# Emptying six PSUM banks in the second and third group of the next head: a two-layer graph kernel

## The chip, the cores and the metric

One core of a Trainium2 chip. The time is device microseconds (us) of one execution, lower is better. The engines are TensorE (PE, its weight loads are shown apart as PEld), VectorE (DVE), ScalarE (ACT), GpSimd (POOL) and SyncE (SP), which issues the transfers.

## The reference

A block of two graph layers on 2048 nodes with 512 features, each behind a layer norm and a ReLU and with a residual around it. The first layer is attention with 16 heads of width 32, masked by a 0/1 adjacency; the second is a quantised graph product.

```python
h = jnp.maximum(_layernorm(x), 0.0)
seq = (h @ W_seq).reshape(N, H, DH)                  # N = 2048, H = 16, DH = 32
scores = leaky_relu(score1[:, :, None] + score2[:, None, :], 0.2)
scores = scores + (1.0 - adj)[None] * -65500.0
hidden = einsum('hij,jhd->ihd', softmax(scores), seq).reshape(N, 512)
x = x + elu(hidden @ W_out + b_out)
h = jnp.maximum(_layernorm(x), 0.0)
...
x = x + matmul(adj / sf, support_q / delta) * sf * delta
```

## The kernel before, in words

The program has three stages: the projections, scores and the transposed adjacency (to about 90 us of the span), the 16 heads (to about 480 us), and the output projection with the whole second layer (the rest). The change touches the second stage alone.

**What a head computes.** The exponential of a leaky ReLU of a sum is one of two products, by the sign of the sum. So a head needs a 0/1 mask (sign of the sum, and adjacency) of 2048 keys by 2048 rows, and products of mask and adjacency with prepared value columns. The keys are 16 tiles of 128, taken in 4 **groups** of 4 tiles (`UG`, `JG`); the rows are 16 tiles too, and accumulate over all four groups.

**TensorE.** A head's 16 row tiles lie in `NB` = 6 PSUM banks, three tiles to a bank (`QB`), one in the last. For each group TensorE goes over banks 0 to 5, and for each row tile and key tile issues a product with the mask (line 1105) and one with the adjacency (line 1109): 2 x 16 x 4 = 128 matmuls for a group, 512 for a head. The heads take turns on the 8 physical banks (`acc_bank`: bank number 6h + b, modulo 8), so head h finds two banks free, and its banks 2, 3, 4 and 5 are the ones that head h-1 used as its 0, 1, 2 and 3. In a head's first group TensorE waits before each bank for the count `evac_done` (line 1099); before each group it waits for `masks_ready`. In the last group it signals each full bank by `bank_full`, and the sixth by `mask_free`.

**VectorE and ScalarE.** Each key tile of a mask is compared in one instruction of 128x2048, on ScalarE (line 540) or on VectorE (`own_masks`, line 835). ScalarE makes 3 of a group's 4 tiles, but 2 in the fourth group of an even head (`ACT_OF`). When the four are there, VectorE cuts them with the adjacency in one instruction (`adjacency`, line 843), which raises `masks_ready`. The masks have two slots (`SLOTS`), so mask making can run ahead of TensorE by more than a head.

VectorE also empties the banks (`evacuate(h, b)`, line 853: a reduction that adds the high and low halves and raises `evac_done`; it waits for `bank_full`, for the sixth bank for `mask_free`), closes a head (`combine`, lines 866 to 873) and prepares the next value columns (`stage_values`, lines 887 to 893, after the head's first `adjacency`). Its instructions run in the order in which the program's loop over heads and groups (lines 904 to 935) writes them: in group g of head h the own masks, perhaps two evacuations of head h-1, the `adjacency`, perhaps one more evacuation; after the fourth group `combine(h - 1)`. Some heads have a little extra there (after heads 1, 2, 3, 5 and 13). After head 15 its own banks are emptied as they fill, and stage three begins.

**Names in the text.** (h, g) is group g (counted from 0) of head h; b0 to b5 are the six banks of a head; "adjacency (15, 0)" is the instruction of line 843 for head 15's first group. The change's "second and third group" are g = 1 and g = 2.

Of the kernel before, what the change touches and what calls it, by code (L numbers as in the profile page):

```python
# [34 lines left out]
def gat_block_kernel(nc, x, adj, w_seq, a1, a2, w_out, b_out, adj_sf, w_l1, wgt_alpha, act_alpha, act_alpha2, out):  # L35
# [56 lines left out]
    with ExitStack() as ctx:  # L92
# [101 lines left out]
        def acc_bank(h, b):  # L194
            return bank[(NB * h + b) % 8]

        def acc_tiles(b):
            return range(QB * b, min(QB * (b + 1), NT))
# [455 lines left out]
        def _(dve):  # L654
# [36 lines left out]
            def quantise_weights():  # L691

                dve.wait_ge(w1_scale_ready, 1)
                dve.tensor_scalar(wstage, wstage, pc("w1_nmean"), pc("w1_scale"), ALU.add, ALU.mult).then_inc(w1_chain, 1)
                dve.wait_ge(w1_chain, 1)
                dve.tensor_scalar(wstage, wstage, -WGT_LEVELS, WGT_LEVELS, ALU.max, ALU.min).then_inc(w1_chain, 1)
                dve.wait_ge(w1_chain, 2)
                dve.tensor_scalar(wqflat, wstage, MAGIC, -MAGIC, ALU.add, ALU.add).then_inc(wq_ready, 1)
# [105 lines left out]
            def wout_peak():  # L804

                dve.wait_ge(wout_in, 16)
                dve.tensor_reduce(pc("wo_part"), wstage3, AX_XY, ALU.max, apply_absolute_value=True).then_inc(wo_part_ready, 1)

            def wout_scales():

                dve.wait_ge(wo_max_ready, 1)
                link(dve.tensor_scalar(pc("wo_c"), pc("wo_max"), 1e-30, None, ALU.max))
                link(dve.reciprocal(pc("wo_r"), pc("wo_c")))
                dve.tensor_scalar(pc("z_back"), pc("wo_c"), pc("v_bound"), DEN_TOP / (V_TOP * W_TOP), ALU.mult, ALU.mult)
                dve.tensor_scalar(pc("wo_scale"), pc("wo_r"), W_TOP, None, ALU.mult).then_inc(zback_ready, 1)

            def wout_low():
                dve.wait_ge(wo_high, 1)
                dve.wait_ge(zback_ready, 1)
                dve.scalar_tensor_tensor(wout16[:, :, 1, :], wstage3, pc("wo_scale"), wout16[:, :, 0, :], ALU.mult, ALU.subtract  # L820
                                         ).then_inc(wo_ready, 1)

            def layer2_scales():

                dve.wait_ge(params_ready, 1)
                dve.wait_ge(empty_in, 16)
                link(dve.tensor_scalar(fscale[:], empty[:], -1.0, 1.0, ALU.mult, ALU.add))
                dve.tensor_scalar(fscale[:], fscale[:], pc("out_scale"), None, ALU.mult)
                dve.wait_ge(brow_in, 16)
                dve.tensor_scalar(brow[:], brow[:], -1.0, None, ALU.add)  # L830

            def own_masks(h, g):

                for key in dve_tiles(h, g):
                    dve.tensor_scalar(masks8[:, h % SLOTS, key, :], s1row[:, h % SLOTS, :], negs[:, key, h:h + 1],  # L835
                                      float(ONE8), ALU.is_ge, ALU.mult).then_inc(masks_made, 1)

            def adjacency(h, g):

                tiles = slice(g * JG, (g + 1) * JG)  # L840
                dve.wait_ge(masks_made, dve_count(h, g))
                dve.wait_ge(act_masks, act_count(h, g))
                dve.tensor_tensor(masksw[:, h % SLOTS, tiles], masksw[:, h % SLOTS, tiles], adjTw[:, tiles],  # L843
                                  ALU.bitwise_and).then_inc(masks_ready, 1)

            def evacuate(h, b):

                if b < NB - 1:
                    dve.wait_ge(bank_full, h * (NB - 1) + b + 1)
                else:  # L850
                    dve.wait_ge(mask_free, (h + 1) * UG)
                tiles = acc_tiles(b)
                dve.tensor_reduce(sums[:, h % 2, tiles.start:tiles.stop].rearrange("p q a c -> p (q a) c"),  # L853
                                  acc_bank(h, b)[:, 0:len(tiles) * HC].rearrange("p (k l c) -> p k c l", k=len(tiles) * 2, l=2),
                                  AX_X, ALU.add).then_inc(evac_done, 1)
# [3 lines left out]
            def combine(h, tiles):  # L859

                combines[0] += 1
                n = combines[0]
                count = tiles.stop - tiles.start
                part = sums[:, h % 2, tiles]
                dve.wait_ge(evac_done, 8 + h * NB + -(-tiles.stop // QB))
                dve.tensor_tensor(part, part, uvals[:, tiles, h, :].unsqueeze(3).to_broadcast([P, count, 2, C]), ALU.mult  # L866
                                  ).then_inc(comb_mul, 1)
                dve.wait_ge(comb_mul, n)
                dve.tensor_tensor(comb[:, tiles], part[:, :, 0, :], part[:, :, 1, :], ALU.add).then_inc(comb_add, 1)
                dve.wait_ge(comb_add, n)  # L870
                dve.reciprocal(rden[:, tiles], comb[:, tiles, DH]).then_inc(rden_done, 1)
                dve.wait_ge(rden_done, n)
                dve.tensor_tensor(seqh[:, tiles, h, 0:DH], comb[:, tiles, 0:DH],  # L873
                                  rden[:, tiles].unsqueeze(2).to_broadcast([P, count, DH]), ALU.mult).then_inc(r_free, 1)
# [3 lines left out]
            def stage_values(h, tiles):  # L878

                if h >= 2:  # L880
                    dve.wait_ge(mask_free, (h - 1) * UG)
                links_staged[0] += 1
                n = links_staged[0]
                part = vtmp[:, h % 2, :, tiles]
                count = tiles.stop - tiles.start
                for a in range(2):
                    ins = dve.tensor_tensor(part[:, a], seqh[:, tiles, h, :],  # L887
                                            expab[:, a, tiles, h].unsqueeze(2).to_broadcast([P, count, C]), ALU.mult)
                ins.then_inc(scaled, 1)
                dve.wait_ge(scaled, n)  # L890
                dve.tensor_copy(values[:, h % 2, :, 0, tiles], part).then_inc(high_ready, 1)
                dve.wait_ge(high_ready, n)
                ins = dve.tensor_tensor(values[:, h % 2, :, 1, tiles], part, values[:, h % 2, :, 0, tiles], ALU.subtract)  # L893
                if tiles.stop == NT:
                    ins.then_inc(staged, 1)
                else:
                    ins.then_inc(staged_most, 1)
# [4 lines left out]
            for h in range(H):  # L902
                dve.wait_ge(s1row_in[h % SLOTS], 16 * (h // SLOTS + 1))
                for g in range(UG):
                    if h >= SLOTS:
                        dve.wait_ge(mask_free, (h - SLOTS) * UG + g + 1)
                    elif h:
                        dve.wait_ge(adj_deg, NP)
                    own_masks(h, g)
                    if h == 0 and g == 0:  # L910
                        dve.wait_ge(adjT_lo, NP)
                        dve.wait_ge(adjT_hi, NP)
                    if h and g >= 2:
                        for b in (3 * g - 6, 3 * g - 5):
                            evacuate(h - 1, b)
                    adjacency(h, g)
                    if h and g >= 2:
                        evacuate(h - 1, 3 * g - 4)
                    if h == 0 and g == 0:
                        dve.wait_ge(seqp_ready, NT)  # L920
                        dve.wait_ge(seq_done, NT)
                        stage_values(0, slice(MOST, NT))
                    if h and g == 0:
                        stage_values(h, slice(0, NT))
                if h:
                    combine(h - 1, slice(0, NT))
                if h == 1:
                    wout_peak()
                if h == 2:
                    layer2_scales()  # L930
                if h == 3:
                    wout_scales()
                if h == 5:
                    wout_low()
                if h == 13:
                    quantise_weights()
# [275 lines left out]
```

## Time and profile before

| what | value |
|---|---|
| median of 3 runs | 622.81 us (620.95 to 624.12) |
| the profiled execution, its own time | 620.84 us |
| its span, first to last instruction | 619.0 us |
| PE, PEld busy | 567.2 us (92%), 473.5 us (76%) |
| DVE busy | 528.5 us (85%) |
| ACT busy | 484.3 us (78%) |
| POOL busy | 87.9 us (14%) |
| mean granted clock of TensorE | 0.983 |

Times in the text count from the span's start. A matmul's row shows 0.19 to 0.22 us, but a new one starts every 0.03 to 0.06 us, since they overlap. A VectorE row that the next instruction does not depend on is overlapped by it too, at its end, so a start-to-start distance can be a little shorter than the duration shown. "[1.18 <-DVE sums L853]" behind a row says that the engine stood idle for 1.18 us before it and that the instruction of line 853 ended that.

### The profile page before, as it was taken

The numbers are of one execution on the slowest core, as the hardware profiler recorded it, in microseconds if no ns is written. First come the engines' busy times: TensorE is split into PE (matmuls) and PEld (weight loads), VectorE is DVE, ScalarE is ACT, GpSimd is POOL, SyncE is SP. The second block draws the span as 40 slices with busy tenths as digits, with TensorE's granted clock in tenths as the row PEclk, the third lists the DMA queues.
The fourth block names the chain that finished last, engine by engine and source line by source line (L and its number), as shares of the span: only waits on it lengthen the run. The fifth ranks groups of instructions, "written<-read, shape, count | busy, mean of one in ns | idle before, by whom it ended". The sixth has DMA issues, their size and how long they took to land.

```text
span 619.0 us, 21047 instructions
## 1 busy us (share of the span) xinstructions
PE 567.2 (92%) x9526; PEld 473.5 (76%) x9526; DVE 528.5 (85%) x651; ACT 484.3 (78%) x378; POOL 87.9 (14%) x159
## 2 busy tenths in 40 slices
PE   2899979797999998999999999998899789899997
PEld 2476549797999997999999999998899344444443
DVE  4779798999999999999999999999994589994321
ACT  2789999999999999999999989989400578875000
POOL 2553060000000000000004000000000455531000
PEclk9799999898999999999999999999999899999999
DMA  8877571020110221110120220110043000000312
GB/s 312 365 279 295 185 222 69 5 71 10 62 71 2 71 87 54 71 71 2 71 71 2 71 71 2 71 71 3 2 146 131 0 1 1 2 2 2 119 70 84
DMA packets 16377, 51.04 MB, mean 82 GB/s; under 512 B 5152, under 2 KB 5408, under 8 KB 13216
## 3 DMA queue, kind: packets, MB, share of 16 engines
q1 hardware_dynamic: 15904, 49.70, 21.8%
q8 instruction: 75, 1.23, 0.9%
q14 instruction: 14, 0.11, 0.1%
q10 hardware_dynamic: 384, 0.00, 0.0%
HBM read 45.36 MB, written 4.33 MB: 80 GB/s over the span
## 4 chain that ended last, share of the span: by engine, by line
ACT 42%; PE 27%; DVE 22%; issue 7%; POOL 1%; DMA 1%; DVEq 0%; ACTq 0%; POOLq 0%
ACT region L540 39%; PE bank L1122 9%; PE bank L1018 6%; DVE region L843 4%; PE bank L1105 4%; DVE region L835 4%; PE bank L1109 2%; DVE region L950 2%; DVE vparts L982 2%; DVE lnst L952 2%; DVE region L962 2%; DVE sums L853 1%; PE bank L1040 1%; PE bank L1028 1%; DMA region<-in_L_gnn_W_seq 1%
## 5 line engine op out<-in xcount | busy, mean ns | idle before, releaser
L1105 PE MATMUL bank<-vparts,region 128*128 128x132 f16 x4096 | 367.8, 222 | 22.4 <-DVE sums L853 19.3
L1105 PEld LDWEIGHTS bank<-vparts,region 128*128 128x128 fp8e4 x4096 | 364.4, 97 | 25.7 <-issue 25.1
L1109 PE MATMUL bank<-vparts,adjT 128*128 128x66 f16 x4096 | 367.2, 193 | 0.2 <-issue 0.2
L1109 PEld LDWEIGHTS bank<-vparts,adjT 128*128 128x128 fp8e4 x4096 | 363.7, 98 | 0.0
L540 ACT ACTIVATE region<-s1row,sharps 128x2048 fp8e4<-128x2048 f32 x181 | 343.7, 1996 | 4.8 <-DMA s1row<-s_rows 4.8
L843 DVE TENSOR_TENSOR region<-region,adjT 128x2048 uint32<-128x2048 uint32 x64 | 146.4, 2288 | 5.1 <-ACT region L540 3.8
L835 DVE TENSOR_SCALAR region<-s1row,negs 128x2048 uint8<-128x2048 f32 x75 | 95.0, 1280 | 0.0
L1122 PE MATMUL bank<-region,adjT 128*128 128x512 f16 x256 | 56.1, 379 | 0.0
L853 DVE TENSOR_REDUCE sums<-bank 128x198 f32<-128x396 f32 x96 | 46.9, 517 | 8.5 <-PE bank L1109 8.5
L1122 PEld LDWEIGHTS bank<-region,adjT 128*128 128x128 fp8e4 x256 | 25.1, 98 | 30.2
L1173 PE MATMUL bank<-wout,region 128*128 128x512 f16 x192 | 45.0, 385 | 0.0
L987 DVE SCALAR_TENSOR_TENSOR s1row<-bank,fscale,region 128x512 f32<-128x512 f32 x16 | 11.7, 749 | 35.1 <-PE bank L1122 35.1
L612 ACT ACTIVATE vparts<-seqh 128x512 f16<-128x512 f32 x16 | 9.9, 622 | 38.6 <-DVE seqh L873 38.6
L455 POOL TENSOR_TENSOR vparts<-seqh,vparts 128x512 f16<-128x512 f32 x16 | 18.2, 1139 | 145.7 <-ACT vparts L612 145.7
L1173 PEld LDWEIGHTS bank<-wout,region 128*128 128x128 f16 x192 | 18.8, 99 | 22.2 <-issue 1.3
L638 ACT ACTIVATE region<-bank 128x1024 f16<-128x1024 f16 x16 | 16.4, 1023 | 14.1 <-PE bank L1150 14.1
L1018 PE MATMUL bank<-region,vtmp 128*128 128x512 f16 x96 | 24.0, 404 | 2.0 <-DVE vtmp L713 2.0
L887 DVE TENSOR_TENSOR vtmp<-seqh,expab 128x528 f32<-128x528 f32 (+2 forms) x34 | 21.4, 670 | 0.2 <-DVE uvals L774 0.2
L1018 PE MATMUL bank<-region,sums 128*128 128x512 f16 x96 | 21.5, 379 | 0.0
L866 DVE TENSOR_TENSOR sums<-sums,uvals 128x1056 f32<-128x1056 f32 (+2 forms) x17 | 20.8, 1224 | 0.6
L441 POOL PARTITION_ALL_REDUCE par<-par x1 | 0.5, 542 | 146.1 <-ACT wq L579 146.1
L893 DVE TENSOR_TENSOR vparts<-vtmp,vparts 128x1056 f16<-128x1056 f32 (+2 forms) x17 | 20.3, 1193 | 0.6
(139 smaller groups left out, 525.1 us busy)
## 6 DMA issues: line engine op xcount, KB each, us to landing
region<-in_adj SPq DMA_DIRECT2D x8, 2048.0 KB, 9.3
s1row<-s_rows SPq DMA_DIRECT2D x16, 1024.0 KB, 4.8
s1row<-in_x SPq DMA_DIRECT2D x4, 1024.0 KB, 7.0
region<-in_x SPq DMA_DIRECT2D x4, 1024.0 KB, 9.7
out_x<-s1row SPq DMA_DIRECT2D x16, 256.0 KB, 2.0
region<-in_L_gnn_W_seq SPq DMA_DIRECT2D x1, 1024.0 KB, 5.6
vparts<-in_L_gnn_W_out SPq DMA_DIRECT2D x1, 1024.0 KB, 11.4
vparts<-in_L_gnn_weight SPq DMA_DIRECT2D x1, 1024.0 KB, 5.9
```

Source lines behind the costliest of these rows:

```text
L540: act.activation(masks[:, h % SLOTS, key, :], s1row[:, h % SLOTS, :], ACT.Sigmoid, bias=sharps[:, key, h:h + 1], scale=SHARP, saturate=Fal ...
L835: dve.tensor_scalar(masks8[:, h % SLOTS, key, :], s1row[:, h % SLOTS, :], negs[:, key, h:h + 1], float(ONE8), ALU.is_ge, ALU.mult).then_in ...
L843: dve.tensor_tensor(masksw[:, h % SLOTS, tiles], masksw[:, h % SLOTS, tiles], adjTw[:, tiles], ALU.bitwise_and).then_inc(masks_ready, 1)
L853: dve.tensor_reduce(sums[:, h % 2, tiles.start:tiles.stop].rearrange("p q a c -> p (q a) c"), acc_bank(h, b)[:, 0:len(tiles) * HC].rearran ...
L866: dve.tensor_tensor(part, part, uvals[:, tiles, h, :].unsqueeze(3).to_broadcast([P, count, 2, C]), ALU.mult).then_inc(comb_mul, 1)
L887: ins = dve.tensor_tensor(part[:, a], seqh[:, tiles, h, :], expab[:, a, tiles, h].unsqueeze(2).to_broadcast([P, count, C]), ALU.mult)
L893: ins = dve.tensor_tensor(values[:, h % 2, :, 1, tiles], part, values[:, h % 2, :, 0, tiles], ALU.subtract)
L1018: ins = pe.matmul(bank[2 + u % 2][:], hT(u)[:, a, c, :], wseq16[:, c, b, 0:D], start=c == 0 and n == 0, stop=c == KC - 1 and n == 2)
L1105: pe.matmul(acc_bank(head, b)[:, q * HC:(q + 1) * HC], masks[:, head % SLOTS, key, tile], vparts[:, head % 2, key, :], start=key == 0 and ...
L1109: ins = pe.matmul(acc_bank(head, b)[:, q * HC + 2 * C:(q + 1) * HC], adjT8[:, key, tile], vparts[:, head % 2, key, 2 * C:HC], start=False, ...
L1122: ins = pe.matmul(bank[t % 8][:], adjT8[:, jt, t * P:(t + 1) * P], supq[:, jt, :], start=jt == 0, stop=jt == NT - 1)
L1173: ins = pe.matmul(bank[2 + u % 2][:], hidT[:, u % 2, a, c, :], wout16[:, c, b, :], start=c == 0 and n == 0, stop=c == KC - 1 and n == 2)
```

## The change

The six evacuations of head h-1 move by one group within head h: b0 and b1 from group 2 to group 1 (between own masks and adjacency), b2 from behind adjacency (h, 2) to behind (h, 1), b3 and b4 from group 3 to group 2, b5 from behind adjacency (h, 3) to behind (h, 2). Their own order and all waits are the same.

```diff
-                    if h and g >= 2:
-                        for b in (3 * g - 6, 3 * g - 5):
+                    if h and g in (1, 2):
+                        for b in (3 * g - 3, 3 * g - 2):
                             evacuate(h - 1, b)
                     adjacency(h, g)
-                    if h and g >= 2:
-                        evacuate(h - 1, 3 * g - 4)
+                    if h and g in (1, 2):
+                        evacuate(h - 1, 3 * g - 1)
```

Only VectorE's order changes. It is shown at head 1, groups 1 to 3 and the start of `combine` (L835 own mask, L843 adjacency, L853 evacuation of head 0's banks, L866 the first step of combine). The rows from group 1's own mask on, which comes just ahead of them, are:

```order
 L835 TENSOR_SCALAR region<-s1row,negs 128x2048
-L843 TENSOR_TENSOR region<-region,adjT 128x2048
-L835 TENSOR_SCALAR region<-s1row,negs 128x2048
-L853 TENSOR_REDUCE sums<-bank 128x198 x2
-L843 TENSOR_TENSOR region<-region,adjT 128x2048
-L853 TENSOR_REDUCE sums<-bank 128x198
-L835 TENSOR_SCALAR region<-s1row,negs 128x2048
-L853 TENSOR_REDUCE sums<-bank 128x198 x2
-L843 TENSOR_TENSOR region<-region,adjT 128x2048
-L853 TENSOR_REDUCE sums<-bank 128x66
```

The same place in the changed program:

```order
+L853 TENSOR_REDUCE sums<-bank 128x198 x2
+L843 TENSOR_TENSOR region<-region,adjT 128x2048
+L853 TENSOR_REDUCE sums<-bank 128x198
+L835 TENSOR_SCALAR region<-s1row,negs 128x2048
+L853 TENSOR_REDUCE sums<-bank 128x198 x2
+L843 TENSOR_TENSOR region<-region,adjT 128x2048
+L853 TENSOR_REDUCE sums<-bank 128x66
+L835 TENSOR_SCALAR region<-s1row,negs 128x2048
+L843 TENSOR_TENSOR region<-region,adjT 128x2048
 L866 TENSOR_TENSOR sums<-sums,uvals 128x1056
```

Ahead of b3 (the first of the second "x2") there is now one adjacency and one own mask less; b5, the 128x66 row, now stands ahead of an own mask, and combine directly behind an adjacency. Every later head moves in the same way; the order of TensorE, ScalarE, GpSimd and SyncE does not change.

## Rows read from the trace of the kernel before

**Rows 1.** The page, share of the span by engine, and the chain that ended last:
```profile
PE 567.2 (92%) x9526; PEld 473.5 (76%) x9526; DVE 528.5 (85%) x651; ACT 484.3 (78%) x378; POOL 87.9 (14%) x159
...
ACT 42%; PE 27%; DVE 22%; issue 7%; POOL 1%; DMA 1%; DVEq 0%; ACTq 0%; POOLq 0%
```
**Rows 2.** Waits, 100 to 480 us for PE, 85 to 480 us for DVE (total us, times, longest):
```profile
PE bank L1105 <- DVE sums L853: 19.3, 15, 2.7
...
DVE sums L853 <- PE bank L1109: 8.5, 3, 7.5
DVE region L843 <- ACT region L540: 3.8, 3, 2.2
```
**Rows 3.** Windows: us, busy us (instructions) of each engine, granted clock, DMA share, GB/s:
```profile
440.00:466.00 26.00, 26.00 (x589) 25.89 (x587) 25.62 (x27) 0.64 (x1) 0.00 (x0) 1.00 0.34 114
```
**Rows 4.** Timeline of DVE in head 8, to adjacency (9, 0) (start us, us, what):
```profile
277.54 2.29 DVE L843 TENSOR_TENSOR region<-region,adjT 128x2048 uint32<-128x2048 uint32 x1
...
283.03 1.28 DVE L835 TENSOR_SCALAR region<-s1row,negs 128x2048 uint8<-128x2048 f32 x1
284.34 2.29 DVE L843 TENSOR_TENSOR region<-region,adjT 128x2048 uint32<-128x2048 uint32 x1
286.55 1.28 DVE L835 TENSOR_SCALAR region<-s1row,negs 128x2048 uint8<-128x2048 f32 x1
287.75 1.04 DVE L853 TENSOR_REDUCE sums<-bank 128x198 f32<-128x396 f32 x2
288.70 2.28 DVE L843 TENSOR_TENSOR region<-region,adjT 128x2048 uint32<-128x2048 uint32 x1
290.90 0.56 DVE L853 TENSOR_REDUCE sums<-bank 128x198 f32<-128x396 f32 x1
291.38 2.47 DVE L835 TENSOR_SCALAR region<-s1row,negs 128x2048 uint8<-128x2048 f32 x2
293.77 1.04 DVE L853 TENSOR_REDUCE sums<-bank 128x198 f32<-128x396 f32 x2
...
296.93 0.28 DVE L853 TENSOR_REDUCE sums<-bank 128x66 f32<-128x132 f32 x1
297.25 1.26 DVE L866 TENSOR_TENSOR sums<-sums,uvals 128x1056 f32<-128x1056 f32 x1
...
301.50 2.29 DVE L843 TENSOR_TENSOR region<-region,adjT 128x2048 uint32<-128x2048 uint32 x1
```
**Rows 5.** Timeline of PE, the one pause of head 8's first group:
```profile
294.48 0.22 PE L1105 MATMUL bank<-vparts,region 128*128 128x132 f16 x1 [1.18 <-DVE sums L853]
```
**Rows 6.** Timeline of DVE at the end of the heads:
```profile
445.44 2.29 DVE L843 TENSOR_TENSOR region<-region,adjT 128x2048 uint32<-128x2048 uint32 x1
...
460.47 1.04 DVE L853 TENSOR_REDUCE sums<-bank 128x198 f32<-128x396 f32 x2
461.43 2.28 DVE L843 TENSOR_TENSOR region<-region,adjT 128x2048 uint32<-128x2048 uint32 x1
...
474.47 0.57 DVE L853 TENSOR_REDUCE sums<-bank 128x198 f32<-128x396 f32 x1 [7.51 <-PE bank L1109]
```
**Rows 7.** Timeline of PE: first matmul of (7, 3), of (15, 1), a late start, the last:
```profile
282.18 0.22 PE L1105 MATMUL bank<-vparts,region 128*128 128x132 f16 x1
...
461.54 0.22 PE L1105 MATMUL bank<-vparts,region 128*128 128x132 f16 x1
...
467.44 0.19 PE L1109 MATMUL bank<-vparts,adjT 128*128 128x66 f16 x1 [0.20 <-issue]
...
478.84 0.19 PE L1109 MATMUL bank<-vparts,adjT 128*128 128x66 f16 x1
```
**Rows 8.** Timeline of DVE in head 1, adjacency (1, 3), b5 and combine:
```profile
124.91 2.29 DVE L843 TENSOR_TENSOR region<-region,adjT 128x2048 uint32<-128x2048 uint32 x1 [0.76 <-ACT region L540]
127.11 0.29 DVE L853 TENSOR_REDUCE sums<-bank 128x66 f32<-128x132 f32 x1
127.44 1.26 DVE L866 TENSOR_TENSOR sums<-sums,uvals 128x1056 f32<-128x1056 f32 x1
```
**Rows 9.** Windows behind (2, 0) and within (14, 0) (columns as Rows 3):
```profile
151.00:158.00 7.00, 7.00 (x127) 7.00 (x125) 6.83 (x11) 7.00 (x5) 0.00 (x0) 0.76 0.43 152
...
430.00:438.00 8.00, 3.79 (x79) 3.39 (x76) 8.00 (x9) 8.00 (x5) 0.00 (x0) 1.00 0.00 1
```

## The prediction, as put on record

> **What bounds the kernel now.** I read first the page's busy shares and its chain [rows 1]. They point in different directions: PE is busiest (92%), the chain names ACT for 42%. Neither settles who sets the end of the 16 heads, so I read the waits there [rows 2]. VectorE waited for ScalarE three times only, 3.8 us in all, and ScalarE cannot be the limit after that, whatever share the chain gives it. VectorE waited for TensorE 8.5 us, and 7.51 of that is one wait after its last head's masks [rows 6]. TensorE waited 15 times, 19.3 us, always for an evacuation (line 853), never in that time for a mask. A window late in the heads [rows 3] shows what is left: VectorE busy 25.62 of 26.00 us with no wait, TensorE 26.00. The reader is to see two streams side by side: VectorE's never stops, and TensorE's stops only where VectorE empties a bank late.
>
> How late is seen in head 8. b3 of head 7 is the first instruction of the row at 293.77, about 0.56 us long, so done at 294.33 [rows 4]; TensorE's matmul into head 8's last bank starts at 294.48 [rows 5]. TensorE itself needs 26.00/589 = 0.0441 us a matmul [rows 3], 5.65 us for a group of 128 and 22.6 us for a head, while VectorE takes 23.96 us from adjacency (8, 0) to (9, 0) and, with one own mask of 1.20 less, 22.76 us in an odd head [rows 4]. So VectorE's stream paces the heads, and TensorE hangs behind it by a fixed distance: from a head's first adjacency to b3. For head 15: adjacency (15, 0) starts at 445.44, b3 at 460.47, 15.03 us later [rows 6]; b3 ends at 461.03, TensorE does the one tile of bank 5 (0.35 us) and starts (15, 1) at 461.54 [rows 7], so 0.16 us go for the release. Then three groups follow, to 479.03 (478.84 + 0.19, rows 7), 15.3 us after the last adjacency ended (461.43 + 2.29, rows 6) where one group, 5.65, would do. The distance is what the change acts on.
>
> **The change part by part.** It adds and removes no instruction and no transfer. Each start-to-start distance below is from head 8 [rows 4].
>
> 1. b3 comes nearer to the head's start. Before: adjacency and value columns 5.49, own mask 1.31 (the adjacency behind it waits for its end), adjacency 2.21, own mask 1.20, two evacuations 0.95, adjacency 2.20, one evacuation 0.48, own mask 1.20: 15.04, as in head 15 (head 8 itself has two own masks there). After: 5.49 + 1.20 + 0.95 + 2.20 + 0.48 + 1.20 = 11.52. **Term 1: -3.51 us.** It counts once, not per head: TensorE can go no faster than VectorE's heads, it only follows at a shorter distance.
>
> 2. VectorE's own stream. Today combine waits for b5 just ahead of it: 0.32 us from start to start (296.93 to 297.25) for an instruction of 0.28. Moved, b5 stands ahead of an own mask that does not depend on it; no row shows that pair, but independent pairs overlap by 0.08 (an own mask of 1.28 in 1.20, an evacuation of 0.56 in 0.48), so I take 0.20: 0.12 saved in each of heads 2 to 14, 13 x 0.12 = 1.56. In head 1 adjacency (1, 3) had to wait for ScalarE and starts at 124.91 either way, and combine follows it 0.33 earlier [rows 8]. The adjacency of group 3 now stands behind its own mask and costs 0.11 more, and that of group 1 as much less. **Term 2: -1.9 us** on adjacency (15, 0). Its bounds are 0 (the pair behaves as today) and -2.2 (0.02 more a head).
>
> 3. Masks become ready later within a head. By the same distances adjacency (h, 1) starts 7.64 after (h, 0) instead of 6.80, (h, 2) 12.47 instead of 11.16, (h, 3) some 0.2 later. TensorE starts (h, 1) at 11.52 + 0.56 + 0.16 + 0.35 = 12.59; its mask is ready at 7.64 + 2.29 = 9.93: cover of 2.7 us, and 3.5 or more in the next two groups. At the next head's start the cover is 12.59 + 3 x 5.65 - 22.76 - 2.29 = 4.5, or 3.3 after an even head. After the heads with extra work it is smaller, but TensorE then stops for b0 to b3 anyway, which sets its place anew. **Term 3: 0.**
>
> 4. Waiting for banks. An evacuation that comes a group earlier can find its bank not full; behind it all of VectorE would stand. b1 is now reached 5.49 + 1.20 + 0.48 = 7.17 after adjacency (h, 0) starts. Its bank is full 6 of 16 tiles (2.12 us) into the preceding head's last group: 12.59 + 2 x 5.65 + 2.12 = 26.01 after that head's first adjacency, which is 3.3 or 2.1 in this head's count. Slack of 4 to 5 us. **Term 4: 0.**
>
> 5. The late start at 467.44 [rows 7] is TensorE without a releaser while the residual input is being loaded. It may move or vanish; I leave it, with a bound of -0.4.
>
> Stage three starts when head 15's banks fill, on idle engines (VectorE has waited 7.51 us, rows 6), so it moves as a whole. **Sum: -3.5 - 1.9 = -5.4 us.** The profiled execution took 620.84 us (span 619.0 and 1.84 around it), so its like would take 615.4. That execution lies 2.0 below the median of the three runs (622.81). All four together have a median of 621.9; I set the forecast against it: 616.5 us, 0.87% less. I take 0.5%, about 3.1 us, as the least that a measurement of this kernel can tell from no change.
>
> Inside the heads TensorE still pauses, since the sum of its pauses is what VectorE's heads are longer: by my steps for b3 in nearly every head, and for b2 and b0 in some.
>
> **The rivals.**
>
> *A. Only VectorE's work counts.* If the end of the heads were tied to VectorE's last masks, a shorter distance of TensorE would give nothing, and the time would fall by term 2 at most: 620.0 to 621.9. The Trainium skill's "Perfetto Trace Analysis" (Identifying the Most-Contended Engine) has one optimise the engine of highest occupancy, judging TensorE by its weight loads; by the rows that is DVE (85% against 76%, rows 1), and no work leaves it. For it: no wait stops VectorE before 466 us. Against it: TensorE ends 15.3 us after the last adjacency ended, and the next VectorE instruction waits for exactly that. Chance 0.10.
>
> *B. VectorE held at a bank, slower.* Today's (7, 3) starts at 282.18 [rows 7], so bank 1 is full at 284.30. Against today's TensorE the moved b1 of head 8 would be reached at 277.54 + 7.17 = 284.71: slack of 0.4 us only. The 4 us of item 4 are there only if TensorE really catches up. If it does not, a wait of w in each of heads 2 to 15 costs 14w against -5.4: the gain is gone at w = 0.4, and from w = 0.61 the kernel is over 0.5% slower; w = 0.8 gives 621.9 - 5.4 + 11.2 = 627.7. Against it: such a lock would not hold itself. From b1 the round through adjacency, b2, own mask, b3, the last tile, two groups and two banks is 0.48 + 2.20 + 0.48 + 1.20 + 0.56 + 0.16 + 0.35 + 11.30 + 2.12 = 18.9 us, under a head's 22.7, so each head wins slack back. Chance 0.07.
>
> *C. TensorE's clock.* Behind head 2's first group, in which TensorE stopped for evacuations, the granted clock was 0.76 over 7.00 us, so part of it ran at the lower level, and 127 matmuls took 1.4 us more than at 0.0441 each. Around the stops of head 14, where TensorE was busy for only 3.79 of 8 us, it stayed 1.00 [rows 9]. The change makes pauses shorter and more frequent. "Perfetto Trace Analysis" (Matmul Optimizations) asks for matmuls back to back because the engine scales with its use. Inside the heads a loss is absorbed, since b3 sets TensorE's place anew; in head 15 it would count: one such loss leaves -4.0 (617.9), one in each of its four groups about 0 (621.9). Chance 0.11, split evenly over that stretch.
>
> That the change does not do what it says I exclude: the evacuations keep their order, so each count TensorE waits for means the same bank.
>
> **How the numbers follow.** My forecast gets 0.72. Faster by over 0.5%: all but 0.02 of that, and half of C: 0.76. Within 0.5%: A, the rest of C and the 0.02: 0.17. Slower: B, 0.07. The range: at the low end 616.5 less 0.3 (term 2's bound), 0.4 (item 5) and 1.8 for where the runs fall (three runs spread over 3.2 us); that is 614.0. At the high end, term 2 at 0 gives 618.4, C 617.9 to 621.9, A from 620.0: 620.8 leaves out B, part of A and of C, together under 0.2.
>
> **What would show it.** VectorE without a wait before its last head's end, adjacency (15, 0) near 443.5, b3 of head 14 about 11.5 us behind it (now 15.0), TensorE's last matmul near 473.4, VectorE's long wait about 7.51 - 3.5 = 4.0 us, and TensorE's waits for line 853 in more and shorter pieces, some 14 to 16 us in all. I am wrong if VectorE waits for PE inside heads 2 to 14 (B), if TensorE's waits move to line 843 (item 3), if the clock falls in head 15 (C), or if the last matmul stays near 477 to 479 (A).

## The result, and the profile after

The changed kernel takes 617.05 us (median of 6 runs, 615.52 to 617.22) against 622.52 us for the kernel before (6 runs, 620.95 to 624.12): a ratio of 0.9907, 95% interval 0.9886 to 0.9928. Its profiled execution took 616.97 us, span 615.2.

The waits inside the heads, over the stretches of [rows 2] (total us, times, longest; rows whose work lies in stage three are left out):

```profile
PE bank L1105 <- DVE sums L853: 9.0, 20, 0.5
PE bank L1105 <- issue: 5.4, 4, 2.4
...
PE bank L1109 <- issue: 0.9, 1, 0.9
...
```
```profile
DVE sums L853 <- PE bank L1109: 5.8, 3, 4.8
DVE region L843 <- ACT region L540: 4.4, 3, 2.2
...
```

TensorE's waits for evacuations fell from 19.3 us in 15 pieces to 9.0 in 20, none above 0.5. VectorE still waits for TensorE three times only, after its last head: the change did not stop it at a bank. New are 5.4 us that the profile can't name a releaser for ("issue"), ahead of the first matmuls of heads 2, 3, 6 and 14.

The timeline of VectorE: adjacency (1, 3), which answers to [rows 8], and head 15, which answers to [rows 6]:

```profile
125.09 2.29 DVE L843 TENSOR_TENSOR region<-region,adjT 128x2048 uint32<-128x2048 uint32 x1 [0.89 <-ACT region L540]
...
443.65 2.29 DVE L843 TENSOR_TENSOR region<-region,adjT 128x2048 uint32<-128x2048 uint32 x1
...
449.14 1.28 DVE L835 TENSOR_SCALAR region<-s1row,negs 128x2048 uint8<-128x2048 f32 x1
450.33 1.04 DVE L853 TENSOR_REDUCE sums<-bank 128x198 f32<-128x396 f32 x2
451.29 2.28 DVE L843 TENSOR_TENSOR region<-region,adjT 128x2048 uint32<-128x2048 uint32 x1
453.49 0.56 DVE L853 TENSOR_REDUCE sums<-bank 128x198 f32<-128x396 f32 x1
453.97 1.27 DVE L835 TENSOR_SCALAR region<-s1row,negs 128x2048 uint8<-128x2048 f32 x1
455.16 1.04 DVE L853 TENSOR_REDUCE sums<-bank 128x198 f32<-128x396 f32 x2
456.12 2.28 DVE L843 TENSOR_TENSOR region<-region,adjT 128x2048 uint32<-128x2048 uint32 x1
458.32 0.28 DVE L853 TENSOR_REDUCE sums<-bank 128x66 f32<-128x132 f32 x1
458.52 1.27 DVE L835 TENSOR_SCALAR region<-s1row,negs 128x2048 uint8<-128x2048 f32 x1
459.83 2.29 DVE L843 TENSOR_TENSOR region<-region,adjT 128x2048 uint32<-128x2048 uint32 x1
462.04 1.25 DVE L866 TENSOR_TENSOR sums<-sums,uvals 128x1056 f32<-128x1056 f32 x1
...
469.87 0.57 DVE L853 TENSOR_REDUCE sums<-bank 128x198 f32<-128x396 f32 x1 [4.82 <-PE bank L1109]
```

b3 starts 455.16 - 443.65 = 11.51 behind adjacency (15, 0) (15.03 before), and adjacency (15, 0) itself comes 1.79 earlier. Part of what lies ahead of that has nothing to do with the change: VectorE waits for ScalarE at adjacency (1, 3) in both executions, at 124.91 before and 125.09 now. From there to adjacency (15, 0) VectorE took 320.53 us before and takes 318.56 now, 1.97 less. b5 and the own mask behind it start 0.20 apart (458.32, 458.52).

TensorE's timeline, answering to [rows 7]: the first matmul of (14, 0), the first of (15, 1), the late start, the last of the heads:

```profile
425.49 0.22 PE L1105 MATMUL bank<-vparts,region 128*128 128x132 f16 x1 [2.39 <-issue]
...
456.22 0.22 PE L1105 MATMUL bank<-vparts,region 128*128 128x132 f16 x1
...
462.82 0.19 PE L1109 MATMUL bank<-vparts,adjT 128*128 128x66 f16 x1 [0.91 <-issue]
...
474.23 0.19 PE L1109 MATMUL bank<-vparts,adjT 128*128 128x66 f16 x1
```

(15, 1) starts 461.54 - 456.22 = 5.32 us earlier. The late start that was 0.20 us is now 0.91 and takes 0.7 of that back, so the heads end 4.61 earlier. From there to the end of the span the profiled execution of before took 140.2 us and this one 140.9; in the profiled executions of the experiments below it lies between 139.3 and 141.1 in all but two, so 0.7 is within what such executions differ by. The single pair of executions thus shows -3.9 us, the medians -5.5, by the ratio -4.5 to -7.1 us; the traces account for 4.6 to 4.8 at the end of the heads, and the rest of the medians' difference is not placed.

### The profile page after: what moved, and what is told of

It reads as the page before. It is cut to its first block, busy times and chain, and to the rows that moved or that the text cites. A ratio compares the mean times of both kernels' runs of the same rounds, so it can differ in the third digit from the quotient of the medians.

```text
span 615.2 us, 21047 instructions
## 1 busy us (share of the span) xinstructions
PE 568.4 (92%) x9526; PEld 473.4 (77%) x9526; DVE 526.7 (86%) x651; ACT 483.9 (79%) x378; POOL 87.0 (14%) x159
## 4 chain that ended last, share of the span: by engine, by line
ACT 36%; DVE 29%; PE 22%; issue 7%; DMA 3%; POOL 1%; DVEq 0%; ACTq 0%; POOLq 0%
ACT region L540 34%; DVE region L843 9%; PE bank L1122 9%; DVE region L835 5%; PE bank L1018 5%; DVE sums L853 2%; DMA region<-in_adj 2%; DVE vparts L982 2%; PE bank L1105 2%; DVE region L950 2%; DVE lnst L952 1%; DVE region L962 1%; DVE sums L866 1%; PE bank L1173 1%; DVE vtmp L887 1%
## 5 line engine op out<-in xcount | busy, mean ns | idle before, releaser
L843 DVE TENSOR_TENSOR region<-region,adjT 128x2048 uint32<-128x2048 uint32 x64 | 146.3, 2286 | 5.7 <-ACT region L540 4.4
L835 DVE TENSOR_SCALAR region<-s1row,negs 128x2048 uint8<-128x2048 f32 x75 | 94.9, 1277 | 0.0
L853 DVE TENSOR_REDUCE sums<-bank 128x198 f32<-128x396 f32 x96 | 46.7, 514 | 5.8 <-PE bank L1109 5.8
L1173 PE MATMUL bank<-wout,region 128*128 128x512 f16 x192 | 46.5, 394 | 0.0
L866 DVE TENSOR_TENSOR sums<-sums,uvals 128x1056 f32<-128x1056 f32 (+2 forms) x17 | 20.7, 1218 | 0.1
```

What stands on the lines that cost most here:

```text
L1173: ins = pe.matmul(bank[2 + u % 2][:], hidT[:, u % 2, a, c, :], wout16[:, c, b, :], start=c == 0 and n == 0, stop=c == KC - 1 and n == 2)
```

## The experiments

Times are ratios to the kernel before, run on the same chip beside each experiment. The edits are given against the change (where an edit adds a line, TensorE's lines 1105 and 1109 appear as 1106 and 1110 in its rows). First, whether the distance counts once, whatever came ahead.

**Head 15 alone.** The first of the two groups is 1 in head 15 and 2 elsewhere.

```diff
-                    if h and g in (1, 2):
-                        for b in (3 * g - 3, 3 * g - 2):
+                    first = 1 if h == H - 1 else 2
+                    if h and g in (first, first + 1):
+                        for b in (3 * (g - first), 3 * (g - first) + 1):
...
```

> The evacuations are moved in head 15 alone (those of head 14), everywhere else they stand as before. Term 1 read literally (the distance from adjacency (15, 0) to b3 counts once, whatever came ahead): TensorE's last matmul 3.5 us earlier than before, time -3.5, about 619.0. Its rival: the distance is only room that TensorE must first use up. It starts (15, 0) at 455.73 in the trace of before and cannot be at the last bank before 455.73 + 15 x 0.353 = 461.03, where it is at 461.18 now: then the time moves by -0.15 only, about 622.4, ratio 1.000. A saving shared out over the heads would give -5.4/15 = -0.4.

Measured: ratio 0.9996 (0.9975 to 1.0016), no gain. VectorE's timeline at the moved b0 and b1:

```profile
454.21 0.57 DVE L853 TENSOR_REDUCE sums<-bank 128x198 f32<-128x396 f32 x1 [0.37 <-PE bank L1110]
455.27 0.57 DVE L853 TENSOR_REDUCE sums<-bank 128x198 f32<-128x396 f32 x1 [0.49 <-PE bank L1110]
```

The literal reading of term 1 is out. TensorE came into head 15 no earlier than before, and even stopped VectorE for 0.9 us: rival B's mechanism, in a head where TensorE had not caught up. The stop had a second cause. In this execution TensorE's clock had also fallen inside head 14:

```profile
439.00:447.00 8.00, 6.94 (x130) 6.97 (x131) 7.86 (x10) 3.23 (x2) 0.00 (x0) 0.79 0.01 2
```

So (15, 0) started 9.23 us behind the adjacency's end instead of 8.01, and the 1.2 us used up the slack of 0.4 that the prediction gives for a TensorE that has not caught up. With the last four heads (below), head 12 meets a TensorE at the usual 8.0, and VectorE does not wait there. The missing gain does not hang on it: the ratio is that of twelve runs.

**All heads but the last.** The same lines with `first = 1 if h < H - 1 else 2`.

> The evacuations are moved in heads 1 to 14 and stand as before in head 15. By the prediction's steps b3 of head 14 is again 15.0 us behind adjacency (15, 0), so term 1 is gone and term 2 stays: -1.9 us against before, about 620.6, ratio 0.997, with TensorE's last matmul 3.5 us later than in the change. If each head gave its own share, 14/15 of the whole would stay: -5.1, about 617.4.

Measured: 0.9943 (0.9919 to 0.9967), -3.5 us within -2.1 to -5.0. The expected 0.997 lies just outside, and so does the ratio of about 0.992 that a saving shared out over the heads would give, so the time does not decide. The trace does:

```profile
444.75 2.29 DVE L843 TENSOR_TENSOR region<-region,adjT 128x2048 uint32<-128x2048 uint32 x1
...
459.79 1.04 DVE L853 TENSOR_REDUCE sums<-bank 128x198 f32<-128x396 f32 x2
```
```profile
460.85 0.22 PE L1106 MATMUL bank<-vparts,region 128*128 128x132 f16 x1
```

b3 of head 14 is again 15.04 behind adjacency (15, 0), and (15, 1) starts 16.10 behind it, as before (461.54 - 445.44), where the change has 12.57: the whole of term 1 is gone. From adjacency (1, 3) at 126.19 to the last matmul of the heads at 477.79 it took 351.60 us, against 353.93 before: 2.3 less, 2.0 of it in VectorE's stream. What of the 3.5 us lies beyond that is not placed. Term 1 needs the last head, and the first run says it needs those ahead too.

**The last four heads.** `first = 1 if h >= H - 4 else 2`.

> The evacuations are moved in heads 12 to 15 only. After the run with head 15 alone (no gain, and VectorE waiting for banks there) the theory is: the shorter distance is room that TensorE must use up, at most what its pauses are in the heads where it is moved. In before TensorE's delays are 1.4 us in head 12, 0.1 in head 13 and 5.1 in head 14 (against 3.5 us of room), so four heads suffice for all of term 1, and term 2 gives 3 x 0.12 = 0.4: -3.9 against before, about 618.7, ratio 0.994. b1 of head 11 is reached 0.4 us after its bank is full, so VectorE does not wait. If every head gave a share, 4/15 of the change's gain would show: -1.4, ratio 0.998. If what failed in head 15 alone (VectorE stopped at a bank, nothing won) held for any number of heads, the ratio would be 1.000.

Measured: 0.9943 (0.9922 to 0.9964), as expected. Adjacency (14, 0) and TensorE's start of head 14:

```profile
422.56 2.29 DVE L843 TENSOR_TENSOR region<-region,adjT 128x2048 uint32<-128x2048 uint32 x1
```
```profile
428.23 0.22 PE L1106 MATMUL bank<-vparts,region 128*128 128x132 f16 x1 [0.23 <-issue]
```

TensorE started heads 12, 13, 14 and 15 at 8.0, 6.8, 3.4 and 3.4 us behind their first adjacency's end (before: 8.0, 8.0, 4.2, 8.0): the room was used up in three heads, mostly ahead of head 14, where VectorE's extra work lets TensorE come near. The gain does not add up per head.

**b5 alone put back** behind adjacency (h, 3), ahead of combine.

```diff
                     adjacency(h, g)
-                    if h and g in (1, 2):
-                        evacuate(h - 1, 3 * g - 1)
+                    for b in ((), (2,), (), (5,))[g]:
+                        if h:
+                            evacuate(h - 1, b)
```

> The change with b5 alone put back behind adjacency (h, 3), directly ahead of combine, which then waits for its end again. Term 2 is undone, term 1 stays: 0.12 us more a head and 0.33 in head 1, +1.9 against the change and -3.5 against before, about 619.0, ratio 0.9944. If the wait ahead of combine costs nothing (term 2 at its bound of 0), the time is the change's, ratio 0.991.

Measured: 0.9936 (0.9915 to 0.9957). The expected 0.9944 lies inside, 0.991 just outside; the intervals of this run and of the change overlap, so here too the trace decides:

```profile
126.05 2.29 DVE L843 TENSOR_TENSOR region<-region,adjT 128x2048 uint32<-128x2048 uint32 x1 [1.09 <-ACT region L540]
...
446.62 2.29 DVE L843 TENSOR_TENSOR region<-region,adjT 128x2048 uint32<-128x2048 uint32 x1
```

From adjacency (1, 3) to adjacency (15, 0) VectorE took 320.57 us, as before the change (320.53), against 318.56 with b5 moved: the wait ahead of combine costs 2.0 us. Term 2 stands.

**One group earlier still.** b0 to b5 in groups 0 and 1: `((0, 1), (3, 4), (), ())[g]` ahead of the adjacency, `((2,), (5,), (), ())[g]` behind it.

> All six evacuations one group earlier still: b0 and b1 ahead of adjacency (h, 0), b2 behind it, b3 and b4 ahead of (h, 1), b5 behind it. This is rival B made real: VectorE reaches b0 and b1 before TensorE has filled them. From adjacency (h, 0) on: TensorE starts head h 6.1 behind it (value columns staged, with b2 ahead of them), three groups 16.96, bank 1 full after 2.12, release 0.12, the evacuation 0.48: 25.8 us a head where VectorE's work is 22.7 or 23.8. Expected: VectorE waits for PE in every head, some 29 us in all, and the time is about +23 against before, 645. If each head wins slack back (the prediction's argument against B, if it held here too), VectorE does not wait in most heads and the time is within 3 us of the change.

Measured: 668.54 us, ratio 1.0722 (1.0667 to 1.0778), worse than the 645 expected. VectorE waited for PE 45.8 us in 28 pieces. VectorE at head 8's b0 and b1, and TensorE's window in that head's first group:

```profile
302.06 0.57 DVE L853 TENSOR_REDUCE sums<-bank 128x198 f32<-128x396 f32 x1 [4.01 <-PE bank L1110]
303.12 0.57 DVE L853 TENSOR_REDUCE sums<-bank 128x198 f32<-128x396 f32 x1 [0.49 <-PE bank L1110]
```
```profile
309.50:316.50 7.00, 6.75 (x121) 6.78 (x122) 6.97 (x8) 7.00 (x5) 0.00 (x0) 0.76 0.01 2
```

From one head's b0 to the next's it is 27.3 us (302.06 to 329.38), not 25.8. The mechanism is rival B's; what my expectation left out is that TensorE, having paused over 3 us ahead of every head, ran the first group at a granted clock of 0.76, 7.1 us instead of 5.65. So moving further in this direction is where the change turns into a loss.

**Four banks in group 1.** `((), (0, 1, 2, 3), (4,), ())[g]` ahead of the adjacency, `((), (), (5,), ())[g]` behind it.

> From the change: b0 to b3 all ahead of adjacency (h, 1), b4 ahead of (h, 2), b5 behind it. b3 is then reached 5.49 + 1.20 + 3 x 0.48 = 8.13 behind adjacency (h, 0), and its bank is full 4.1 at the latest. TensorE no longer waits for banks in a head's first group, only for the value columns, from which it starts 5.67 behind adjacency (h, 0) (3.38 behind its end, as the profile of the change shows in most heads). So (15, 1) starts 11.3 behind it instead of 12.6: -1.3 us against the change, about 615.8, ratio to before 0.989. If TensorE were still held by something else (the distance is not what sets the end), the time is the change's, 0.991; if adjacency (h, 1), now 0.96 later, starves it, there are waits for line 843 in group 1 and nothing is won.

Measured: 0.9885 (0.9860 to 0.9910), against 0.9907 for the change: a difference that the two intervals do not settle. The trace settles the mechanism. In most heads up to 13 TensorE starts group 1 about 11.3 behind the first adjacency, as expected. Then VectorE has its three extra instructions, and (14, 0) starts so:

```profile
425.61 0.27 PE L1106 MATMUL bank<-vparts,region 128*128 128x132 f16 x1 [3.65 <-DVE vparts L893]
```
```profile
425.70:433.70 8.00, 8.00 (x127) 8.00 (x127) 8.00 (x9) 8.00 (x6) 0.00 (x0) 0.67 0.01 3
```

Behind a pause of 3.65 us the granted clock is 0.67 over 8 us, one group takes 8.12 us instead of 5.65, and TensorE starts (15, 1) at 456.35, still 12.6 behind adjacency (15, 0) instead of 11.3. The 1.3 us of shorter distance was there and was not made up in time. This row also names what TensorE waits for at a head's start: the value columns of line 893.

**One mask more on ScalarE**, in the even heads from 4 on.

```diff
-        return ACT_OF[h % 2][g] if h else ACT_FIRST[g]
+        return (ACT_OF[h % 2][g] if h < 4 else 3) if h else ACT_FIRST[g]
```

> The change, with the second own mask of VectorE in group 3 of the even heads from 4 on given to ScalarE (3 of 4 tiles in every group). VectorE's stream loses 6 own masks of 1.20 us: if it paces the heads, adjacency (15, 0) comes 7.2 us earlier and so does all behind it: -7.2 against the change, about 609.9, ratio to before 0.980. ScalarE then has 12 tiles a head, 12 x 1.893 = 22.7 us, against 22.7 for VectorE; it is 8 us ahead at head 4, and loses 1.9 in each of heads 4, 8 and 10 to other work. Rival: ScalarE is the limit (the chain of before names it for 42%): then adjacency waits for line 540 and the time stays at the change's 617 or rises.

Measured: 610.58 us, 0.9788 (0.9756 to 0.9819), as expected. Adjacency (15, 0) comes here:

```profile
437.39 2.29 DVE L843 TENSOR_TENSOR region<-region,adjT 128x2048 uint32<-128x2048 uint32 x1
```

From adjacency (1, 3), at 126.02, that is 311.37 us, 7.19 less than in the change: six masks of 1.20. VectorE waited for ScalarE as little as before (4.6 us, 3 times). VectorE's stream paces the heads, and the chain's ACT share of 42% [rows 1] was misleading.

**Both.**

> Both of the two above: four banks in group 1, and 3 of 4 tiles on ScalarE from head 4 on. If they are independent terms, -1.3 - 7.2 = -8.5 against the change: about 608.6, ratio to before 0.978. TensorE needs 22.6 us a head against VectorE's 22.64, so it would have almost no pause in heads 8 to 12; a bank wait of VectorE there would cost part of it.

Measured: 610.22 us, 0.9781 (0.9757 to 0.9806). Four banks in group 1 added nothing to speak of over the mask alone (0.9788), and the trace shows the same reason: (14, 0) took 8.24 us and TensorE started (15, 0) 5.95 behind the adjacency's end.

**The quantisation moved off head 13**, to behind head 15's masks, where VectorE waits anyway; once on the change, once on both.

```diff
-                if h == 13:
+                if h == 15:
                     quantise_weights()
```

> The change, with the quantisation of the second layer's weights (three VectorE instructions, 3.78 us in a row) moved from behind head 13 to behind head 15's masks, where VectorE waits for TensorE anyway (4.82 us in the profile of the change). VectorE's stream is 3.8 us shorter, TensorE's pause ahead of (14, 0) (2.39 us) goes, and its granted clock, 0.79 behind that pause, should stay 1.00. TensorE had caught up by (15, 1) in the change, so nothing of the clock's loss reaches the end there: -3.8 against the change, about 613.3, ratio to before 0.985. If the loss of clock reached the end, -4.1 or more.

Measured: 613.60 us, 0.9847 (0.9817 to 0.9877), as expected; the clock stays 1.00 from 409 to 433 us.

> The kernel with four banks in group 1 and one mask more on ScalarE, with the quantisation moved in the same way. There TensorE's pause ahead of (14, 0) was 3.8 us, the following group took 8.24 us instead of 5.65 at a low clock, and TensorE started (15, 0) 5.95 behind the adjacency's end instead of 3.38: it had not caught up. If the clock is what ate four banks' gain, the move gives more than its own 3.8: (15, 1) starts 11.3 behind adjacency (15, 0), -6.3, of which about 1.2 is given back as the quantisation ends after head 15's first bank is full: -5.1, about 605.3, ratio to before 0.970, no group with a clock under 1.00 near head 14. If only VectorE's work counts, -3.8 less those 1.2: 607.6, ratio 0.974.

Measured: 605.60 us (4 runs), 0.9711 (0.9680 to 0.9742). It beats both kernels. By the ratios it gains some 4.4 us over its base (0.9781), and their intervals do not tell that from the 3.8 us of VectorE's moved work. The traces do: from adjacency (15, 0) to the last matmul of the heads the base took 31.4 us and this kernel 29.4, so 2.0 us came on top of the earlier adjacency. TensorE starts (15, 1) 11.5 behind it, where the base had 13.9. TensorE's windows at the place where the clock fell, and VectorE behind its last head:

```profile
417.00:425.00 8.00, 8.00 (x186) 8.00 (x183) 8.00 (x9) 8.00 (x6) 0.00 (x0) 1.00 0.02 4
425.00:433.00 8.00, 8.00 (x186) 8.00 (x184) 7.86 (x9) 8.00 (x5) 0.00 (x0) 1.00 0.01 3
```
```profile
457.28 1.23 DVE L698 TENSOR_SCALAR wq<-vparts 128x2048 f16<-128x2048 f32 x1
458.42 0.56 DVE L853 TENSOR_REDUCE sums<-bank 128x198 f32<-128x396 f32 x1
459.47 0.57 DVE L853 TENSOR_REDUCE sums<-bank 128x198 f32<-128x396 f32 x1 [0.48 <-PE bank L1110]
```

TensorE has no pause near head 14 and is busy throughout; the quantisation ends just as the first bank is full, so it costs hardly any of the 1.2 I had set aside.

**The residual input's load held until head 15 is done.**

```diff
-            sp.wait_ge(mask_free, (H - 1) * UG)
+            sp.wait_ge(mask_free, H * UG)
```

> The change, with the load of the residual input held until head 15 is done (it started with head 14 done and ran at over 350 GB/s beside (15, 0) to (15, 1)). If this load causes TensorE's pause without a releaser at the end of (15, 1) (0.91 us in the change, 0.20 in before, item 5), there is no such pause, and head 15 ends 1.1 us earlier. The load then takes 13 us from about 473, is needed at about 484, and holds stage three up by some 2.6 us: in all +1.5, about 618.5. If the pause is there all the same, the load is not its cause.

Measured: 619.78 us, 0.9951 (0.9917 to 0.9985). By the ratios that is 2.7 us more than the change, where 1.5 was expected. TensorE has no late start in head 15 any more: (15, 2) starts 5.66 behind (15, 1), where it was 6.73 in the change, and the heads, counted from adjacency (1, 3), end 1.1 us earlier. So the pause needs the load. The load alone does not make it: with four banks in group 1 it ran through the same place, and TensorE lost 0.06 us there:

```profile
461.00:463.00 2.00, 2.00 (x49) 1.99 (x47) 2.00 (x2) 0.00 (x0) 0.00 (x0) 1.00 1.05 393
```

Held back, the load costs more than it gives:

```profile
488.06 0.69 DVE L966 SCALAR_TENSOR_TENSOR region<-region 128x512 f32<-128x512 f32 x1 [4.78 <-DMA region<-in_x]
```

## Why the prediction was right, and where it was not

The time was forecast at 616.5 us and is 617.05; the forecast ratio of 0.9913 lies inside the measured interval. That the medians differ by 5.5 us where the sum says 5.4 is closer than the steps deserve, and partly luck: in the traced pair the heads end 4.6 us earlier, since item 5 had the wrong sign.

1. *Term 1, the distance, -3.51.* Measured 15.03 to 11.51, -3.52. The sentence with it, that it counts once and not per head, is half right. It does not add up per head (last four heads, 0.9943), but it does not come by itself in one head either (head 15 alone, 0.9996): TensorE must make the room up, and can do so only by the pauses it has. What the step did not ask is how many heads that takes; in the run with the last four it was three (12 to 14).
2. *Term 2, VectorE's own stream, -1.9.* The pair of b5 and own mask starts 0.20 apart, as taken. From adjacency (1, 3), where VectorE waits for ScalarE in either kernel, to adjacency (15, 0) it took 1.97 us less, and putting b5 back costs 2.0.
3. *Term 3, later masks, 0.* The size holds: TensorE is not delayed. The cover was misstated. I reckoned 4.5 and 3.3 us at a head's start, against the mask alone, and left out that TensorE also waits there for the value columns, which VectorE finishes 3.4 us later. The cover is 1.2 us after an odd head and nothing after an even one, or behind extra work of VectorE. Ahead of heads 2, 3, 6 and 14 TensorE waits 5.4 us, and starts each time 3.4 us behind the adjacency's end. The profile names no releaser there; in the run with four banks in group 1 it names line 893 at the same place. So the waits for line 853 came to 9.0 us and not to 14 to 16.
4. *Term 4, bank waits, 0.* No wait of VectorE for a bank inside a head. The slack depends on TensorE having caught up, as rival B said: in head 15 alone it had not, and VectorE waited 0.9 us once the clock had put TensorE another 1.2 us behind.
5. *The late start, left at 0 with a bound of -0.4.* Wrong in sign: 0.20 became 0.91 us, +0.7 to the heads' end. It needs the load of the residual input, as the run with the load moved shows; what else it needs stays open.

Rival A fell: TensorE's last matmul came 4.6 us earlier, where term 2 alone gives 2.0. VectorE's work does count in full (six masks less on it gave their 7.2 us), but 3.5 us of this change came from a shorter distance, with no VectorE work removed. The Trainium skill's "Perfetto Trace Analysis" (Identifying the Most-Contended Engine) has one optimise the engine of highest occupancy first; the 7.2 us agree with it, and the 3.5 us are a gain that occupancy does not point to. Rival B is real one group further on (1.0722), and my argument against it, that a head wins slack back, holds only while the round through TensorE is shorter than a head. Rival C did not decide this change, since its loss in head 14 was absorbed (clock 0.79 from 425 to 433 us, TensorE back at its distance by (15, 1)); but it decided what a further step was worth.

## What to carry to other kernels

Where two engines run side by side and each shows little idle time, ask by what distance the second follows the first, and which instruction in the first one's order sets it; moving that instruction forward moves the end by the distance, provided that the follower has pauses enough ahead of the end to catch up. Before moving an evacuation forward, work out when its bank is full after the move, not before it. And list all that the follower waits for at the same place: the mask was ready, the value columns were not.

## What the runs showed of the hardware

- TensorE's clock can fall behind a pause, and the loss then outlasts it. After 2.39 us without a matmul (the change, ahead of (14, 0)) the granted clock was 0.79 over the next 8 us; after 3.65 us it was 0.67 over 8 us and a group of 5.65 us took 8.12, so one pause cost 2.5 us more than itself. Part of such a stretch runs at 1.2 GHz, the rest at 2.4. In the windows behind stops of at most 2.11 us, broken by matmuls, it was 1.00 in head 14 of the kernel before [rows 9] but 0.76 behind head 2's. And in the run with all heads but the last, the same pause of 2.39 us ahead of (14, 0) was followed by a clock of 1.00:

```profile
426.59 0.22 PE L1106 MATMUL bank<-vparts,region 128*128 128x132 f16 x1 [2.39 <-issue]
```
```profile
427.00:435.00 8.00, 7.07 (x158) 6.83 (x156) 8.00 (x9) 8.00 (x5) 0.00 (x0) 1.00 0.02 5
```

So the single pause's length does not settle it. The Trainium skill's "Perfetto Trace Analysis" (Matmul Optimizations) asks for matmuls back to back. The traces agree in that each fall named here came behind pauses, though not each pause brought one.
- A transfer that no instruction of TensorE waits for can go with a stop of it: with the residual load running beside head 15 (301 GB/s from 451 to 465 us) TensorE paused for 0.91 us with no releaser, and with the load moved away it did not. In nine of the twelve kernels with the load in place the pause was 0.20 to 0.91 us, each time at the same matmul of head 15. Two had none, and in these the load was over by then; one lost 0.06 us with the load at 393 GB/s (four banks in group 1). What stops TensorE is open.
- An instruction that waits for the end of the one just ahead on VectorE costs about 0.12 us more than one that does not (0.32 against 0.20 us behind b5). From adjacency (1, 3) to (15, 0) that was 2.0 us of this kernel's gain.
